# Delta's product in its old slot in one round, and unread products on TensorE in three places of a Mamba and mixture-of-experts kernel

### Which function is being tuned?

```python
def _mamba(x, ...):
    xin, z = jnp.split(jnp.einsum('btd,ed->bte', x, in_proj_w), 2, axis=-1)
    xp = jnp.pad(xin, ((0, 0), (D_CONV - 1, 0), (0, 0)))          # D_CONV = 8
    xc = silu(sum((xp[:, k:k + T, :] * conv_w[:, k] for k in range(D_CONV))) + conv_b)
    dbl = jnp.einsum('btd,ed->bte', xc, x_proj_w)                 # dt (8), B (16), C (16)
    delta = softplus(jnp.einsum('btr,dr->btd', dt, dt_proj_w) + dt_proj_b)
    # h_t = h_(t-1) * exp(delta * A) + delta * B * xc,  y_t = sum over 16 states of h_t * C_t
    y = (scan(...) + xc * D_param) * silu(z)
    return jnp.einsum('btd,ed->bte', y, out_proj_w)

# attn block, on the normalised input
x = x + _mamba(_layernorm(x, ln1_g, ln1_b), ...)
h = relu(_layernorm(x, ln2_g, ln2_b) @ w1.T + b1)
x = x + h @ w2.T + b2

# experts, on the normalised sum of the input and the block above
probs = softmax(flat @ router_w)                                  # 8 experts
topk_w, topk_idx = top_k(probs, 2)                                # weights divided by their sum
h = silu(einsum('td,edf->etf', flat, w1)); y = einsum('etf,efd->etd', h, w2)
out = einsum('td,te->td', y, weights)
```

### Which lines change?

In the one round that scans but has no unit in the middle stage (round 0), delta's product goes back to slot 3 on TensorE, xc on ScalarE to slot 2, and the softplus to slot 3, behind the decays of that slot. Eight more products that nobody reads are put into slot 14 of round -1, ahead of the conv of the second unit, and three into slot 2 of each of the rounds 2 to 8, ahead of that slot's broadcast, with a wait for the last reader of their bank. The 20 products of round -1 now write to the bank pO and not to pH.

```diff
--- before.py
+++ after.py
@@ -19,6 +19,7 @@
 PAIRS = NE // 2
 WARM = 20
 PE_SUMMED = 2
+FILL_LEAD, FILL_ROUND = 8, 3
 EPS_LN, EPS_TOP = 1e-5, 1e-9
 EPS_PAIR = EPS_LN * EPS_LN / (1.0 + EPS_LN)
 PAIR_GAIN = (1.0 + EPS_LN) ** -0.5
@@ -234,6 +235,10 @@
         def added(b):
 
             return b - PE_SUMMED + 1
+
+        def early(st):
+
+            return st[MIDDLE] is not None
 
         def slot_in(st, busy, idle):
 
@@ -490,14 +495,26 @@
                     return {13: (NS, NS + 1, NS + 2), 15: (NS + 3,)}.get(n, ())
                 return () if i == LEAD + 1 and n < 2 else (n + 2,)
 
+            def keep_busy(bank, count):
+
+                for k in range(count):
+                    nc.tensor.matmul(bank[:, :], convw[0][:, 0, :], convw[1][:, 0:4, :], start=True, stop=True)
+
             def body(i):
                 st = stages(i)
                 if i == 1:
                     pe.wait_ge(wb_loaded, 16 * BACK_LOADS)
                 for n in range(NS):
                     if i == LEAD and n == 8:
-                        for k in range(WARM):
-                            nc.tensor.matmul(pH[0][:, :], convw[0][:, 0, :], convw[1][:, 0:4, :], start=True, stop=True)
+                        keep_busy(pO, WARM)
+                    if i == LEAD and n == 14:
+                        keep_busy(pO, FILL_LEAD)
+                    if n == 2 and st[SCAN] is not None and st[EXPERT] is not None:
+                        if st[EXPERT] == 0:
+                            pe.wait_ge(ysum_done, 2)
+                        else:
+                            pe.wait_ge(silu_done, st[EXPERT] * NE * FE - 1)
+                        keep_busy(pH[0], FILL_ROUND)
                     for m in broadcasts_at(i, n):
                         b, m = state_at(st, m)
                         if b is not None:
@@ -508,7 +525,7 @@
                     for k, (name, slots, stage, *_) in enumerate(turns):
                         for part, slot in enumerate(slots):
                             b = st[stage] if slot < NS else st[stage + 1]
-                            if name == "delta" and st[SCAN] is not None:
+                            if name == "delta" and early(st):
                                 continue
                             if slot % NS == n and b is not None:
                                 if part == 0:
@@ -516,7 +533,7 @@
                                 product(st, name, b, part)
                     if not (st[SCAN] is None and n == 2):
                         experts(st, n)
-                    if n == 1 and st[SCAN] is not None and st[FRONT] is not None:
+                    if n == 1 and early(st) and st[FRONT] is not None:
                         wait_bank(i, DELTA)
                         product(st, "delta", st[FRONT], 0)
 
@@ -645,7 +662,7 @@
                             nc.scalar.activation(xnT[0][:, 0:KC - 1], xnT[0][:, at:at + KC - 1].bitcast(FP32), ACT.Copy).then_inc(halohi_done, 1)
                             act.wait_ge(halohi_done, sum(goes_on(k) for k in range(norms + 1)))
                         nc.scalar.activation(xnT[0][:, KC - 1:KC - 1 + length(norms)], wide(xn1, norms), ACT.Copy).then_inc(xnhi_done, 1)
-                    if front is not None and n == slot_in(st, 1, 2):
+                    if front is not None and n == (1 if early(st) else 2):
                         act.wait_ge(conv_mm, front + 1)
                         if front >= 2:
                             act.wait_ge(ysum_done, 2 * front - 3)
@@ -671,7 +688,7 @@
                         nc.scalar.activation(of(bc, front), pG[BANK["bc"]][0:BCP, 0:length(front)], ACT.Copy).then_inc(bchi_done, 1)
                     if n == 3:
                         decays_and_silu(i, st, n)
-                    if front is not None and n == 3 and st[SCAN] is None:
+                    if front is not None and n == 3 and not early(st):
                         softplus_head(front)
                     if middle is not None and n == 6:
                         act.wait_ge(t2_mm, middle + 1)
@@ -699,7 +716,7 @@
                         decays_and_silu(i, st, n)
                     if n != 14:
                         weigh_even(st, n)
-                    if front is not None and n == 2 and st[SCAN] is not None:
+                    if front is not None and n == 2 and early(st):
                         softplus_head(front)
                     if norms is not None and n == 10 and st[SCAN] is not None:
                         normalise_input(norms)
```

### What did one profiled run look like?

How to read it: one execution, slowest core, us unless ns; L and a number is a source line. 1 busy time by engine, 2 the same in 40 slices (tenths; PEclk the granted TensorE clock), 3 DMA queues, 4 the chain that set the end, 5 groups by cost and what they waited for, 6 DMA issues and landing times.

```text
span 511.8 us, 8093 instructions
## 1 busy us (share of the span) xinstructions
PE 448.4 (88%) x2549; PEld 340.8 (67%) x2549; DVE 402.7 (79%) x827; ACT 411.1 (80%) x787; POOL 362.4 (71%) x405
## 2 busy tenths in 40 slices
PE   1768678789899998999899989988998998999896
PEld 0544234346568865787578767866787787888885
DVE  3464796888998899889997999899988859866331
ACT  3498668588899989997899799978896968876673
POOL 3464976878699669975997599759976765765111
PEclk9988979799899999999999999999998999999999
DMA  7652142042118240755065506650633153140000
GB/s 234 210 224 109 44 188 99 1 166 97 69 33 206 97 162 4 184 147 185 4 174 155 185 4 163 167 186 3 152 95 104 33 135 105 28 77 1 22 12 10
DMA packets 20234, 54.69 MB, mean 107 GB/s; under 512 B 1984, under 2 KB 13808, under 8 KB 15072
## 3 DMA queue, kind: packets, MB, share of 16 engines
q1 hardware_dynamic: 16640, 41.60, 23.5%
q0 software_dynamic: 3552, 12.58, 12.5%
HBM read 39.24 MB, written 2.36 MB: 81 GB/s over the span
## 4 chain that ended last, share of the span: by engine, by line
PE 42%; DVE 25%; ACT 17%; issue 10%; POOL 4%; SPq 1%; DMA 0%; DVEq 0%; POOLq 0%; ACTq 0%
PE pO L477 13%; PE pH L467 8%; DVE hs L874 7%; PE pG L423 5%; PE pG L402 5%; ACT dA L553 4%; DVE pBC L762 3%; PE pG L431 3%; DVE ym L846 2%; PE pH L445 2%; PE pBC L434 2%; POOL hC L1002 2%; DVE hC L774 2%; ACT L687 2%; DVE ysum L781 2%
## 5 line engine op out<-in xcount | busy, mean ns | idle before, releaser
L1002 POOL TENSOR_TENSOR hC<-hs,hC 128x512 f32<-128x512 f32 (+1 forms) x144 | 172.6, 1220 | 51.2 <-DVE hs L874 51.2
L874 DVE TENSOR_TENSOR_SCAN hs<-dA,pBC 128x512 f32<-128x512 f32 (+1 forms) x128 | 146.2, 1142 | 0.3
L477 PEld LDWEIGHTS pO<-m2w,hm 128*128 128x128 f32 x1024 | 122.8, 193 | 12.3 <-issue 10.6
L477 PE MATMUL pO<-m2w,hm 128*128 128x128 f32 x1024 | 128.0, 277 | 2.1 <-ACT ym L573 1.5
L467 PE MATMUL pH<-x3T,m1wp 128*128 128x512 f32 (+1 forms) x432 | 112.7, 397 | 9.7 <-ACT hm L612 9.6
L762 DVE TENSOR_TENSOR pBC<-u,pBC 128x512 f32<-128x512 f32 (+1 forms) x144 | 90.1, 627 | 33.2 <-PE pBC L434 32.8
L467 PEld LDWEIGHTS pH<-x3T,m1wp 128*128 128x128 f32 x432 | 73.9, 191 | 29.2 <-ACT hm L612 12.0
L612 ACT ACTIVATE hm<-pH 128x512 f32<-128x512 f32 (+1 forms) x144 | 72.6, 548 | 25.1 <-PE pH L467 23.8
L553 ACT ACTIVATE dA<-delta,negA 128x512 f32<-128x512 f32 (+1 forms) x144 | 84.5, 666 | 0.2
L434 PE MATMUL pBC<-bc,sel 96*128 96x512 bf16 (+1 forms) x144 | 53.8, 376 | 22.6 <-DVE hs L874 20.9
L982 POOL TENSOR_TENSOR xs<-xs,ym 128x512 f32<-128x512 f32 (+1 forms) x36 | 44.8, 1244 | 29.3 <-DVE ym L846 29.3
(11 more groups left out here) (109 smaller groups left out, 648.5 us busy)
## 6 DMA issues: line engine op xcount, KB each, us to landing
hC<-crows SPq DMA_DIRECT2D x28, 1024.0 KB, 4.8
hC<-hC POOLq DMA_DIRECT2D x10, 1024.0 KB, 7.2
hC<-crows SPq DMA_DIRECT2D x8, 512.0 KB, 3.9
hC<-hC POOLq DMA_DIRECT2D x4, 512.0 KB, 5.2
out<-xs SPq DMA_DIRECT2D x7, 256.0 KB, 4.6
hid<-in_moe_w SPq DMA_DIRECT2D x1, 1024.0 KB, 6.2
m2w<-in_moe_w SPq DMA_DIRECT2D x1, 1024.0 KB, 6.9
xs<-in_x SPq DMA_DIRECT2D x2, 256.0 KB, 2.8
```

What stands on the lines that cost most here:

```text
L477: last = nc.tensor.matmul(tok(pO, j), hm[:, (e % 2) * FE + f, j * P:(j + 1) * P], m2w[:, e, f, :], start=(f == 0), stop=(f == FE - 1))
L874: nc.vector.tensor_tensor_scan(hs[:, n % R_H, 0:length(scan)], dA[:, n, 0:length(scan)], wide(B_bank(scan, n), scan), carry[:, n:n + 1] if ...
L1002: nc.gpsimd.tensor_tensor(hC[:, n, 0:length(scan)], hs[:, n % R_H, 0:length(scan)], hC[:, n, 0:length(scan)], ALU.mult).then_inc(hC_done, 1)
```

### How fast was the old version?

| | |
|---|---|
| median of 3 runs | 515.68 us (513.29 to 516.69) |
| the profiled execution's own time | 513.63 us |
| its span in the trace | 511.8 us |
| TensorE matmul busy | 448.4 us (88%), 2549 instructions |
| VectorE busy | 402.7 us (79%) |
| ScalarE busy | 411.1 us (80%) |
| GpSimd busy | 362.4 us (71%) |
| mean granted TensorE clock | 0.971 |
| chain that ended last | PE 42%, DVE 25%, ACT 17%, issue 10%, POOL 4% |

### What was predicted before the run?

The prediction took TensorE to set the order in the second round, where the change acts first. From 515.7 us it took off 3 and 1, with perhaps 0.5 more, giving 511.2 us, range 506.5 to 515.5.

### What happened to the run time?

The edit hardly moved the run time (-0.32%).

Before and after were timed side by side, 20 runs each: 514.5 us before and 512.87 us after, a ratio of 0.9968 with a 95% interval of 0.9955 to 0.9982. The change makes the kernel faster by 1.6 us, about a third of what was forecast. The profiled execution after has a span of 509.8 us (511.76 us by its own time), and a mean granted clock of 0.986 instead of 0.971.

The account below looks back on a forecast made before the run.

Parts of the forecast that it names:

- The broadcast waits only for the conv: Second round: VectorE's broadcast no longer waits for xc and delta's product, so it comes 1 to 1.8 us sooner.
- The eight products cost nothing and lift the conv's clock: Ahead of the second conv: 2.1 us of products fit 2.42 us of idle; at 2.4 GHz the conv ends about 2 us sooner.
- Rounds -1 and 0 together: 3 us: Start of the scan: it may resume 3.7 us earlier, taken as 3 us because softplus follows six decays and z's product waits.
- The three products in the third slots of seven rounds cost next to nothing: Third slots of seven rounds: the products' 0.8 us fit the steady round's 0.81 us of idle before the broadcast; no gain either.
- The dip of the clock in round 7 comes back as 1 us: Eighth scanned round: six matmuls took 2.75 us instead of 1.65 on the chain of waits; filling may return 1 us.
- Perhaps 0.5 us from a dip that moves away: A clock dip that moves away, place not named, perhaps bringing 0.5 us more.

### Why the prediction had the direction right and the size wrong

The main cause of the measured gain is that delta's product and xc left the path of the broadcasts in round 0, the first round that scans. With that part alone the kernel took 511.16 us beside 514.39, a ratio of 0.9943 (0.9923 to 0.9964). In its one traced execution (512.78 us) rounds 0 and 1 hold 1.5 us of this gain. Four of its six executions were faster, at a mean granted clock of 0.986 to 0.989 that none of the 41 executions of the kernel before reached there (0.971 to 0.979); where they gained the rest is not shown. The products that nobody reads add nothing to it that could be measured: the eight ahead of the conv gave 1.0009 alone, the three in the third slots 1.0002 alone. The whole change measured 0.9968 (512.87 beside 514.5 us).

The prediction put the change at 4.5 us under the 515.7 us then known, to 511.2 us. The time fell in its range, but the change itself brought 1.6 us, about a third of that. Step by step:

- **The broadcast waits only for the conv (1 to 1.8 us forecast).** Right, and this is the part that carries the result. VectorE's wait for it fell by 1.9 us, from 4.33 to 2.40, with this part alone, and in the trace rounds 0 and 1 got 1.5 us shorter.
- **The eight products cost nothing and lift the conv's clock (about 2 us forecast).** The mechanism was right: they took 2.19 us of an idle time of 2.42, and nine conv matmuls fell from 4.18 us, partly at 1.2 GHz, to 2.34 at 2.4 GHz. As a gain it was mis-sized. Alone the eight products gave nothing, because xc hung on ScalarE, whose gate of z ended only at about 45.4 us: TensorE then stood idle for 2.88 us in front of delta's product. Beside the move of delta's product they shortened rounds 0 and 1 by 0.5 us in the traces, and the times do not show it.
- **Rounds -1 and 0 together: 3 us.** This term failed; the traces show 2.0. The broadcast did come 4.5 us sooner, more than the 3.7 forecast. The prediction named what would take some of it back, that the softplus follows six decays and z's product waits for it, but allowed 0.7 us. It took 2.5 (4.5 less the 2.0 left): TensorE waited 2.88 us for the softplus to read the bank. With z's product of round 0 in the other bank, and the rest as in the change, that wait was gone, the broadcast behind it came 3.2 us sooner, and rounds 0 and 1 fell from 84.1 to 81.7 us.
- **The three products in the third slots of seven rounds cost next to nothing.** Wrong in two of them. The 0.81 us of idle had been read in a steady round, and in rounds 3 to 6 it held: they took 208.2 us before and 208.3 after. In round 8, the last that scans, TensorE had no idle time in that place before; it is on the chain of waits there, and the three products stand on it with 0.70 us. With the products left out of that round it was 0.7 us shorter. Round 2 was 0.3 us longer in the trace, and about as much with these products alone in the kernel before.
- **The dip of the clock in round 7 comes back as 1 us.** Not borne out. In the two profiles the round got 0.8 us shorter, but that this is the products' work is not shown. The dip had been read in one profile, and three kernels without any product in the third slots went through round 7 in 45.6 us, as fast as with them, at a granted clock of 1.00. How often the dip comes in the kernel before is not recorded: 18 of its 41 executions beside the parts had the mean clock of the profiled one, 0.971, and they did not take longer than the others (on average 513.8 beside 514.7 us in one session, 513.7 beside 514.1 in the other). The three products alone, costs and gains together, gave 1.0002.
- **Perhaps 0.5 us from a dip that moves away.** Not seen. Over 120 to 146 us, in round 2, the granted clock was 1.00 after and 0.93 before, and the round took 48.0 us against 47.7.

Set together from the two profiles: 2.0 us in rounds 0 and 1, 0.8 in round 7 and 0.2 at the start won, 1.0 lost in rounds 2 and 8. How much the third-slot products cost in the median stays open: with delta's product moved and the eight products ahead of the conv the ratio was 0.9951 (0.9932 to 0.9970) without them and 0.9968 (0.9955 to 0.9982) with them, and these intervals overlap.

A dip of the clock can also cost the kernel less than it costs TensorE. With delta's product moved and none of the new unread products, the granted clock was 0.87 from 120 to 146 us:

```profile
120.00:146.00 26.00, 23.57 (x103) 16.80 (x102) 22.35 (x49) 22.15 (x39) 19.83 (x25) 0.87 0.12 42
```

The time from the eighth to the last scan of round 2 was then 24.1 us, against 23.2 in the whole change, which had 1.00 in that stretch: 0.9 us. The kernel before, with 0.93, also took 23.2 us. The Trainium skill, page "TensorE: Matmul & The Clock Gate", section Terms, puts the penalty at the throttled time multiplied by the share of pulses that the gate holds back. A mean of 0.87 over 26 us is 6.8 us at the lower level, so an estimate by that rule is half of this, 3.4 us. The trace does not bear that out for the time of the kernel, only 0.9 us of it; six expert matmuls of that stretch did take 2.91 us instead of 1.65.

### What carries over to other kernels?

On an engine that works in order, what is gained by moving a wait off one instruction is only kept if the next instruction that waits on the same chain does not inherit it: before pricing a move, follow the moved reader to the next user of its bank. Work that only keeps the clock up must be priced round by round, since a gap that hides it in the steady rounds can be missing in the last one. And a clock dip seen in one execution should be found in a second one before its removal goes into a sum.

### What did the runs show of the hardware that was not expected?

The same program gets a different mean granted clock in different executions, and its time can follow. With only delta's product, xc and the softplus moved, four executions had 0.986 to 0.989 and took 510.4 to 511.6 us; two had 0.972 and 0.973 and took 512.6 and 512.8. So a difference of 2 us between two single profiles of this kernel may come from the clock alone. It need not follow: of the kernel before, measured beside it, five executions at 0.971 took 513.8 us on average and fifteen at 0.975 took 514.8.

In the one profile of each kernel, filling one gap also moved the dips rather than removing them. With the eight products alone the conv ran at full clock, and the clock fell after the 2.88 us of idle that followed: 0.80 over 45 to 60 us, where the kernel before had 1.00. And three products in the third slot of round 2 did not ensure the clock there: with them the stretch from 120 to 146 us had 1.00 in the whole change, 0.93 with them alone, and 0.87 in the kernel that left them out in round 8 only.
